# mLSTM attention and an FFN on one core: a new order of the gate steps, own PSUM banks for the first chunks, and the scores weighed in two halves

## The diff under test

The positions of many steps move, among them those of the gates. The first chunks' transposes write into the FFN's first two banks and the first chunks' arguments and scores into two of its other four, for as long as these are not in use; T_OWN and S_OWN count these chunks. Waits for the shared banks are moved accordingly. A small Exp is put ahead of the wait for the arguments in the first chunk behind each group's logarithm. The scores are multiplied into the weights in two instructions of four heads each, `weigh` at position 14 and `weigh2` at 15, where the evacuation of the FFN (`add_part(u, 3)`) stands between them. The split of the gates into a high and a low part gets a second step, `side_b2`. Small loads move from ScalarE's queue to SyncE's, one transpose and its copy move from the start into the first gate group, and a logarithm of one column is issued at ScalarE's start.

```diff
-    "T": (-4, 0), "h": (1, 3), "upd": (1, 6), "hT": (2, 6), "inter": (0, 9), "arg": (0, 11), "score": (0, 13),
-    "T_act": (-4, 1), "qn_act": (-5, 13), "exp": (0, 11), "hn": (2, 0), "r": (1, 15), "hhi": (2, 6),
-    "hlo": (2, 7), "hint": (0, 9), "weigh": (0, 14), "hout": (1, 4), "state": (1, 6), "h_stats": (1, 5),
-    "hs": (1, 8), "x1": (1, 11), "o_stats": (1, 11), "coef": (1, 13), "x_stats": (-5, 8), "q_norm": (-5, 12),
-    "norm": (1, 4), "b2": (2, 0), "h_rstd": (1, 8), "rstd": (1, 11), "kg": (1, 0), "decay": (0, 7), "mask": (0, 11),
-    "x_in": (-5, 0), "c_in": (-5, 4), "v_in": (0, 11), "x_res": (1, 3), "res": (1, 14),
+    "T": (-4, 0), "h": (1, 3), "upd": (1, 5), "hT": (2, 6), "inter": (0, 9), "arg": (0, 11), "score": (0, 13),
+    "T_act": (-4, 1), "qn_act": (-5, 14), "exp": (0, 11), "hn": (2, 3), "r": (1, 14), "hhi": (2, 6),
+    "hlo": (2, 7), "hint": (0, 10), "weigh": (0, 14), "weigh2": (0, 15), "hout": (1, 4), "state": (1, 6),
+    "h_stats": (1, 6), "hs": (1, 8), "x1": (1, 10), "o_stats": (1, 11), "coef": (1, 13), "x_stats": (-5, 11),
+    "q_norm": (-5, 12),
+    "norm": (1, 4), "b2": (2, 1), "h_rstd": (1, 9), "rstd": (1, 11), "kg": (1, 0), "decay": (0, 9), "mask": (0, 11),
+    "x_in": (-6, 13), "c_in": (-5, 5), "v_in": (0, 12), "x_res": (1, 4), "res": (1, 13),
 }
 
 GATE = {
     "G1": (-1, 2), "G1_act": (-1, 2), "G2": (-1, 8), "G2_act": (-1, 9), "lf": (-1, 10), "cum": (-1, 11),
-    "gmax": (-1, 13), "nm": (-1, 13), "side_a": (-1, 14), "side_b": (0, 0), "side_c": (0, 1), "exps": (0, 1),
-    "fl": (0, 3), "rside": (0, 6), "ET": (0, 7), "fac": (0, 7),
+    "gmax": (0, 0), "nm": (-1, 15), "side_a": (0, 0), "side_b": (0, 1), "side_b2": (0, 2), "side_c": (0, 4),
+    "exps": (0, 1), "fl": (0, 3), "rside": (0, 6), "ET": (0, 7), "fac": (0, 7),
 }
 
 FIRST = {
-    "h": 16, "upd": 18, "hT": 36, "inter": 8, "arg": 6, "score": 12, "exp": 9, "hn": 33, "r": 31, "hhi": 37,
-    "hlo": 39, "hint": 17, "weigh": 10, "hout": 18, "state": 22, "h_stats": 22, "hs": 24, "x1": 25, "o_stats": 25,
-    "coef": 29, "norm": 23, "h_rstd": 23, "kg": 17, "decay": 4, "mask": 9, "v_in": 4, "x_res": 16, "res": 28,
-    "b2": 32,
+    "h": 16, "upd": 18, "hT": 36, "inter": 10, "arg": 8, "score": 8, "exp": 12, "hn": 29, "r": 31, "hhi": 37,
+    "hlo": 39, "hint": 22, "weigh": 15, "hout": 18, "state": 19, "h_stats": 21, "hs": 24, "x1": 24, "o_stats": 24,
+    "coef": 27, "norm": 21, "h_rstd": 21, "kg": 17, "decay": 15, "mask": 12, "v_in": 9, "x_res": 17, "res": 32,
+    "b2": 32, "weigh2": 15,
 }
 FIRST_GATE = {
-    "G1": -13, "G1_act": -10, "G2": -10, "G2_act": -9, "lf": -5, "cum": -4, "gmax": -2, "nm": -4, "side_a": -1,
-    "side_b": -1, "side_c": 3, "exps": 2, "fl": 2, "rside": 6, "ET": 5, "fac": 3,
+    "G1": -13, "G1_act": -10, "G2": -10, "G2_act": -7, "lf": -4, "cum": -2, "gmax": -2, "nm": -2, "side_a": -2,
+    "side_b": -2, "side_b2": -2, "side_c": 1, "exps": 4, "fl": 4, "rside": 7, "ET": 5, "fac": 4,
 }
 FIRSTS = 4
 
 
-W1_SLOT, W2_POS, SHIFT_POS = 1, 75, 3
+W1_SLOT, W2_POS, SHIFT_POS = 1, 77, 2
 W2_STEP = 5
 WARM = 16
 
-BIAS_AT, HALVES_AT = (-2, 14), (0, 0)
+BIAS_AT, HALVES_AT = (-2, 14), (0, 5)
...
-        zpsum = [pb(f"zpsum{m}") for m in range(SIDE)]
-        l_const, l_gw, l_bias, l_s1c, l_b1 = sem("l_const"), sem("l_gw"), sem("l_bias"), sem("l_s1c"), sem("l_b1")
+        zall = pb("zpsum", (P, SIDE, 512))
+        zpsum = [zall[:, m, :] for m in range(SIDE)]
...
+        T_OWN = sum(place("T", t) < LAGP for t in range(NS))
+        S_OWN = sum(place("score", c) < LAGP + LAG2 - 8 for c in range(NS))
+        def turn_banks(t):
+            return (ypsum[0], ypsum[1]) if t < T_OWN else (bankA, bankB)
+        def score_banks(c):
+            return zall[:, 0:2, :] if c < S_OWN else bank[:, :, :]
+        def shared(stage, s, pos, at):
+            n = past(stage, s, pos, at)
+            return n if n > (T_OWN if stage == "T" else S_OWN) else 0
...
+        back_to_exp = {min(c for c in range(NS) if place("exp", c) >= gate_place("G2_act", n)) for n in range(NB)}
...
-            i = KT * (s - W1_SLOT) + (pos - 4) // 2
-            return (i,) if pos in (4, 6, 8, 10) and 0 <= i < NJ else ()
+            i, k = divmod(POS * (s - W1_SLOT) + pos - 1, POS // KT)
+            return (i,) if k == 0 and 0 <= i < NJ else ()
 
         def w2_due(s, pos, shift):
 
 
         def shift_due(s, pos, after):
 
-            q, at = divmod(POS * (s - W1_SLOT) + pos - 10 - SHIFT_POS - after, POS)
+            q, at = divmod(POS * (s - W1_SLOT) + pos - 13 - SHIFT_POS - after, POS)
...
+            act.wait_ge(c_ready, 1)
+            act.activation(small[:, 7:8], neghalf[:, 0:1], ACT.Ln, scale=-2.0)
+            def q_norm(t):
+                wait(act, s_["qn_shift"], t + 1)
+                act.activation(x_of(t), x_of(t), ACT.Identity, bias=xnm[:, 0:1], scale=xnm[:, 1:2]
+                               ).then_inc(s_["qn_ready"], 1)
+            q_norm(0)
...
+                        if c in back_to_exp:
+                            act.activation(small[:, 7:8], neghalf[:, 0:1], ACT.Exp)
 
                         wait(act, s_["arg_psum"], c + 1)
                         wait(act, s_["h_psum"], c)
-                        act.activation(dmat[:, :, :, :].rearrange("p e r t -> p e (r t)"), bank[:, :, :], ACT.Relu,
+                        act.activation(dmat[:, :, :, :].rearrange("p e r t -> p e (r t)"), score_banks(c), ACT.Relu,
                                        scale=-1.0).then_inc(s_["d_raw"], 1)
                         act.wait_ge(s_["d_raw"], c + 1)
...
+                        if n == 0:
+                            act.wait_ge(c_s1T, 1)
+                            act.activation(s1c[:, :], bankB[:, 0:KT * NJ], ACT.Copy).then_inc(c_gcopy, 1)
...
-                dve.wait_ge(l_const, 64)
-                dve.tensor_scalar(b2h[:, :], b2h[:, :], 0.5, None, ALU.mult)
+                dve.wait_ge(l_gb, 32)
...
-                        dv = dmat[:, :, :, :].rearrange("p e r t -> p e (r t)")
-                        dve.tensor_tensor(dv, dv, bank[:, :, :], ALU.mult).then_inc(s_["scored"], 1)
+                        d0 = dmat[:, 0, :, :].rearrange("p r t -> p (r t)")
+                        dve.tensor_tensor(d0, d0, score_banks(c)[:, 0, :], ALU.mult)
+                    c = due("weigh2", s, pos)
+                    if c >= 0:
+                        d1 = dmat[:, 1, :, :].rearrange("p r t -> p (r t)")
+                        dve.tensor_tensor(d1, d1, score_banks(c)[:, 1, :], ALU.mult).then_inc(s_["scored"], 1)
...
+                    n = gate_due("side_b2", s, pos)
+                    if n >= 0:
                         dve.drain()
                         dve.scalar_tensor_tensor(out=g_x.bitcast(F32R), in0=g_hi, scalar=m_loneg, in1=g_x,
...
+                if u == 0 and k < 2:
+                    wait(pe, s_[("qT_ready", "kT_ready")[k]], T_OWN)
...
+                    if n == 0 and m < 2:
+                        wait(pe, s_["scored"], S_OWN)
...
                     t = due("T", s, pos)
                     if t >= 0:
                         loaded(pe, l_ec, l_ctx, t)
-                        wait(pe, s_["kT_ready"], past("T", s, pos, "T"))
-                        wait(pe, s_["scored"], past("score", s, pos, "T"))
+                        if t < T_OWN:
+                            wait(pe, s_["kT_ready"], t)
+                        else:
+                            wait(pe, s_["scored"], shared("score", s, pos, "T"))
                         for k in range(KT):
-                            last = pe.transpose(bankB[:, k * P:(k + 1) * P], c_of(t)[:, k * P:(k + 1) * P], ident[:, :])
+                            last = pe.transpose(turn_banks(t)[1][:, k * P:(k + 1) * P], c_of(t)[:, k * P:(k + 1) * P], ident[:, :])
                         last.then_inc(s_["kT_psum"], 1)
                         wait(pe, s_["qn_ready"], t + 1)
-                        wait(pe, s_["qT_ready"], past("T", s, pos, "T"))
-                        wait(pe, s_["g_evac"], gates_past("G2", s, pos, "T"))
+                        if t < T_OWN:
+                            wait(pe, s_["qT_ready"], t)
                         for k in range(KT):
-                            last = pe.transpose(bankA[:, k * P:(k + 1) * P], x_of(t)[:, k * P:(k + 1) * P], ident[:, :])
+                            last = pe.transpose(turn_banks(t)[0][:, k * P:(k + 1) * P], x_of(t)[:, k * P:(k + 1) * P], ident[:, :])
                         last.then_inc(s_["qT_psum"], 1)
...
-                        wait(pe, s_["qT_ready"], past("T", s, pos, "arg"))
-                        wait(pe, hlo_ready, past("hT", s, pos, "arg"))
-                        wait(pe, s_["hint_ready"], past("inter", s, pos, "arg"))
-                        wait(pe, s_["g_evac"], gates_past("G2", s, pos, "arg"))
-                        wait(pe, s_["state_ready"], n_upd[past("upd", s, pos, "arg")])
-                        wait(pe, s_["fac_ready"], gates_past("ET", s, pos, "arg"))
```

(98 more changed lines are left out.)

11 lines of the change are left out of this document (4 added, 7 removed).

## The program it belongs to

```python
def _mlstm_cell(q, k, v, ...):                      # 8 heads of 64
    ifg = jnp.concatenate([q, k, v], axis=-1)
    ig = (ifg @ igate_w.T + igate_b).T
    fg = (ifg @ fgate_w.T + fgate_b).T
    ...
    cs = jnp.cumsum(jax.nn.log_sigmoid(fg), axis=1)
    log_D = where(tril, cs[:, :, None] - cs[:, None, :], -inf) + ig[:, None, :]
    max_log_D = jnp.max(log_D, axis=-1, keepdims=True)
    D_mat = jnp.exp(log_D - max_log_D)
    C = jnp.einsum('hsd,htd->hst', qh, kh) / np.sqrt(DH) * D_mat
    normalizer = jnp.maximum(jnp.abs(C.sum(-1, keepdims=True)), jnp.exp(-max_log_D))
    h = jnp.einsum('hst,htd->hsd', C / (normalizer + EPS), vh)
    ...                                             # layer norm over 512, times ln_scale
x = x + mlstm(_layernorm(x), ctx, ctx, ...)
h = _layernorm(x) * ln_gamma + ln_beta
y = silu(h @ dequant(fc1_q, fc1_scales) + fc1_bias)
x = x + x_residual + 0.5 * (y @ dequant(fc2_q, fc2_scales) + fc2_bias)   # one residual x in all
```

## Baseline

| | before |
|---|---|
| median of 3 runs | 1790.64 us (1790.53 to 1791.07) |
| the profiled execution's own time / its span | 1790.91 us / 1789.1 us |
| TensorE matmul busy | 1694.3 us (95%) |
| VectorE, ScalarE, GpSimd busy | 1358.2 (76%), 1192.0 (67%), 1143.2 us (64%) |
| TensorE busy in 0 to 150 us, in three stretches of 50 us | 31.23, 36.52, 36.51 us |
| granted TensorE clock in the same stretches | 0.77, 0.74, 0.85 |
| TensorE busy in 300 to 600, 600 to 1000 us | 293.01, 389.18 us |
| first matmul of the FFN starts at | 129.30 us |

### Its profile

How to read it: one execution, slowest core, us unless ns; L and a number is a source line. 1 busy time by engine, 2 the same in 40 slices (tenths; PEclk the granted TensorE clock), 3 DMA queues, 4 the chain that set the end, 5 groups by cost and what they waited for, 6 DMA issues and landing times.

```text
span 1789.1 us, 37126 instructions
## 1 busy us (share of the span) xinstructions
PE 1694.3 (95%) x13668; PEld 1273.2 (71%) x13668; DVE 1358.2 (76%) x2993; ACT 1192.0 (67%) x2072; POOL 1143.2 (64%) x994
## 2 busy tenths in 40 slices
PE   6769899999999999999999999999999999999998
PEld 4546676777767777776767777777777767777776
DVE  3577987878887787887778788777878777788754
ACT  4566767667666666767676676767667677666654
POOL 1348776667657666665766666676676766666654
PEclk7779999999999999999999999999999999999999
DMA  4433231221222122131212213122221312212110
GB/s 139 147 102 125 83 119 42 72 84 48 90 60 79 59 84 80 34 107 60 78 60 84 80 36 106 55 79 64 73 82 43 106 48 66 72 50 70 42 47 24
DMA packets 100052, 133.10 MB, mean 74 GB/s; under 512 B 11440, under 2 KB 44272, under 8 KB 99872
## 3 DMA queue, kind: packets, MB, share of 16 engines
q1 hardware_dynamic: 96000, 130.06, 23.4%
q10 hardware_dynamic: 3872, 0.68, 0.2%
HBM read 97.14 MB, written 33.55 MB: 73 GB/s over the span
## 4 chain that ended last, share of the span: by engine, by line
PE 74%; DVE 9%; ACT 5%; POOL 4%; issue 3%; DVEq 3%; ACTq 1%; POOLq 0%
PE zpsum L989 31%; PE ypsum L974 24%; PE bank L1151 4%; PE bank L1135 3%; PE bank L1121 2%; PE bank L1107 2%; PE bank L1079 2%; PE bank L1046 2%; POOL ybuf L443 2%; POOL ylo L426 2%; PE bank L1070 1%; PE bank L1024 1%; DVE dmat L767 1%; PE bank L1030 1%; DVE gate_e L903 1%
## 5 line engine op out<-in xcount | busy, mean ns | idle before, releaser
L426 POOL TENSOR_TENSOR ylo<-ybuf,yhi 128x512 fp32r<-128x512 f32 x256 | 329.2, 1286 | 302.8 <-ACT yhi L546 302.2
L974 PE MATMUL ypsum<-hhi,w 128*128 128x512 f32 x1024 | 447.3, 437 | 32.8 <-DVE ybuf L747 13.7
L443 POOL TENSOR_TENSOR ybuf<-ybuf,vhalf 128x512 f32<-128x512 f32 x256 | 358.2, 1399 | 74.5 <-DVE vhalf L747 73.2
L989 PE MATMUL zpsum<-w2h,yhi 128*128 128x512 f32 x1024 | 401.8, 392 | 3.7 <-POOL ylo L426 3.5
L974 PE MATMUL ypsum<-hlo,w 128*128 128x512 f32 x1024 | 402.7, 393 | 0.0
L989 PE MATMUL zpsum<-w2l,yhi 128*128 128x512 f32 x1024 | 402.1, 393 | 0.0
L989 PE MATMUL zpsum<-w2h,ylo 128*128 128x512 f32 x1024 | 400.5, 391 | 0.0
L532 ACT ACTIVATE ybuf<-ypsum,b1c,s1c 128x512 f32<-128x512 f32 x256 | 198.1, 774 | 258.2 <-PE ypsum L974 172.7
L747 DVE SCALAR_TENSOR_TENSOR ybuf<-ypsum,s1c,ybuf 128x512 f32<-128x512 f32 x256 | 190.9, 746 | 142.4 <-PE ypsum L974 84.2
L974 PEld LDWEIGHTS ypsum<-hhi,w 128*128 128x128 f32 x1024 | 191.9, 187 | 136.7 <-issue 40.6
L747 DVE SCALAR_TENSOR_TENSOR vhalf<-ypsum,s1c,vhalf 128x512 f32<-128x512 f32 x256 | 191.2, 747 | 82.9 <-PE ypsum L974 78.2
(11 more groups left out here) (161 smaller groups left out, 2653.5 us busy)
## 6 DMA issues: line engine op xcount, KB each, us to landing
vaug<-in_ctx_dram SPq DMA_DIRECT2D x64, 256.0 KB, 3.7
xres<-in_x_dram SPq DMA_DIRECT2D x64, 256.0 KB, 2.7
resid_scratch<-xres SPq DMA_DIRECT2D x64, 256.0 KB, 2.1
rin<-resid_scratch SPq DMA_DIRECT2D x64, 256.0 KB, 4.5
out_dram<-rin SPq DMA_DIRECT2D x64, 256.0 KB, 3.3
xin<-in_x_dram SPq DMA_DIRECT2D x60, 256.0 KB, 2.8
cin<-in_ctx_dram SPq DMA_DIRECT2D x60, 256.0 KB, 2.7
early_x<-in_L_ffn_fc_q_dram SPq DMA_DIRECT2D x16, 256.0 KB, 3.9
```

The source lines that it names most:

```text
L426: pool.tensor_tensor(ylo[:, (u - 1) % YD, :], ybuf[:, (u - 1) % 2, :], yhi[:, (u - 1) % YD, :].bitcast(F32), ALU.subtract).then_inc(ylo_re ...
L443: pool.tensor_tensor(ybuf[:, u % 2, :], ybuf[:, u % 2, :], vhalf[:, :], ALU.add).then_inc(v_ready, 1)
L974: last = pe.matmul(ypsum[k % 2][:, :], w1[:, k, j * P:(j + 1) * P], ht[:, n % 2, k, :], start=ht is hhi, stop=ht is hlo)
L989: last = pe.matmul(zpsum[m][:, :], yt, wt[:, j, :], start=j == 0 and wt is w2h and yt.tensor is yhi[:, 0, :].tensor, stop=j == NJ - 1 and ...
```

## A guess before measuring

The prediction took TensorE as the limit in the steady part and latency as what it waits on ahead of the FFN: 1790.6 - 16 - 8 = 1766.6 us, given as 1767 us, range 1752 to 1785 us.

## Measured

New time over old: 0.9845, so faster.

| | after |
|---|---|
| median of 4 runs | 1762.56 us (1761.59 to 1765.65), beside 1790.83 us before (1790.53 to 1791.07) |
| ratio to before | 0.9845, 95% interval 0.9828 to 0.9862 |
| the profiled execution's own time / its span | 1765.65 us / 1763.9 us |
| first matmul of the FFN starts at | 125.11 us (129.30 before) |
| the gates' first matmul of the fifth group starts at | 379.13 us (386.31 before) |

The account below looks back on a forecast made before the run.

Parts of the forecast that it names:

- four waits: Steady part, 290 to 1720 us: TensorE loses 11.9 + 8.1 + 6.9 + 5.4 = 32.3 us, 12 to 15 of each.
- the half: Steady part: the change was given half of TensorE's 32.3 us of waits as gain, 16 us.
- the transposes' wait: Steady part: transposes now wait for the multiplication's second half, so some of their 5.4 us should stay.
- 0.97 us of unexplained time: Steady chain: ScalarE waits for nothing shown, right ahead of its Exp; the change was to move it.
- The strongest way to the other side: Steady part: 56 chunks' transposes each wait 0.6 us for the late second half, 34 us more, ending about 1801 us.
- The stretch ahead of the FFN: First 129 us: TensorE waits on latency; own banks and earlier gate work were to gain 8 us.
- The two waits that the prediction named: Ahead of the FFN: arguments' waits on hlo (5.4 us) go, weighted sums' on qT (5.7 us) mostly.

Follow-up runs that it names:

- the kernel with all four parts back: Changed kernel with old gate-step positions (except first group), one multiplication of the scores, no small Exp, first chunks in shared banks: 1789.65 us, ratio 0.9991.

## Looking back

### Why the prediction was right in its total and wrong in one of its parts

**The time.** 1767 us were predicted, with 1752 to 1785 us as the range, and 1762.56 us were measured. The gain was put at 24 us and was 28.3 us.

**What bounds the steady part.** The prediction said that TensorE is the limit there and loses 32.3 us to four waits, about once for each group of four chunks, and that half of it would go. The same list in the changed kernel has 15.7 us, so 16.6 us went, and a group became shorter by 1.6 us (105.8 to 104.2 us). That TensorE's waits set the length of a group held, and the size fits. But the half was a guess and not a sum over the four waits, so that it fits so well is partly luck: the largest of the waits, for VectorE's evacuation into ybuf, stayed (11.9 and 12.0 us), the transposes' wait nearly vanished where some of it was to stay, and of the three means named, the small Exp, the split multiplication and the moved gate steps, the split did nothing.

**The table load.** The prediction took 0.97 us of unexplained time ahead of ScalarE's Exp as part of the chain, which the small Exp ahead of the wait would move. The trace has a table load of 1.28 us there, and the small Exp puts it into ScalarE's wait for the arguments. With the small Exp alone taken out, the kernel took 1771.21 us, 8.65 us more, and TensorE's wait for ScalarE's evacuation rose from 3.2 to 10.7 us. The Trainium skill, on the page "ScalarE: Activation LUTs", section "What ACT_TABLE_LOAD costs", puts the load at about 1283 ns, and this trace agrees with 1.28 us. The page adds a drain of about 1380 ns to every switch, 2.66 us in all; here the Relu ends at 616.28 us, the load runs from 616.30 to 617.58 us and the Exp begins at 617.60 us, so the switch cost 1.28 us and no more.

**The multiplication in two halves.** The prediction counted the split among what would shorten the waits. This is the step that failed. With one multiplication in its place the kernel took 1759.85 us, no longer than the changed one's 1762.56 us (ratios to before 0.9826 and 0.9845, with intervals that overlap, but each of its four runs is below each of the changed kernel's). VectorE had been late because the gates' scan stood ahead of the multiplication and the gates' masking and splits ahead of the evacuations, not because 1.22 us are too long ahead of an evacuation. VectorE's timeline of one group before shows it, first the scan, the multiplication, the masking and the evacuation into vhalf, then the gates' split into a high and a low part and the evacuation into ybuf:

```profile
621.17 0.48 DVE L886 TENSOR_TENSOR_SCAN gates<-gates,small 128x128 f32<-128x128 f32 x1
...
622.14 1.22 DVE L767 TENSOR_TENSOR dmat<-dmat,bank 128x1024 f32<-128x1024 f32 x1 [0.19 <-issue]
623.28 0.57 DVE L896 TENSOR_SCALAR gates<-gates,cmask 128x128 f32<-128x128 f32 x1
...
624.19 0.75 DVE L747 SCALAR_TENSOR_TENSOR vhalf<-ypsum,s1c,vhalf 128x512 f32<-128x512 f32 x1
625.03 1.37 DVE L903 CAST gate_e<-gates 128x128 fp32r<-128x128 f32 x1
626.47 1.25 DVE L905 SCALAR_TENSOR_TENSOR gates<-gate_e,cmask,gates 128x128 fp32r<-128x128 f32 x1
627.64 0.74 DVE L747 SCALAR_TENSOR_TENSOR ybuf<-ypsum,s1c,ybuf 128x512 f32<-128x512 f32 x1
```

TensorE waits 0.40 us for the multiplication and 0.42 and 0.86 us for the two evacuations. Once the gate steps stand elsewhere, the evacuation comes directly behind the whole multiplication and TensorE doesn't wait for it; with one multiplication and the gate steps at their old places the waits for the multiplication and for that evacuation are there (3.0 and 6.8 us in all), and with the gate steps moved both are gone. One wait stays in each group, of 0.7 us, for the evacuation into ybuf, ahead of which the scan (1.40 us) and the masking (0.54 and 1.02 us) now stand in the changed kernel.

**The gate steps.** Moved in a kernel with one multiplication they bring 4.4 us (1764.23 to 1759.85 us), 0.56 us in each of 11 groups on the mean, less 1.7 us lost ahead of the fifth group. The intervals of the two ratios to before overlap (0.9830 to 0.9863 and 0.9811 to 0.9841), but ten of the eleven groups are shorter. In the kernel with the split they are worth 17.6 us (1780.13 us with the gate steps put back), since at their old places they lie between the two halves; some 4.6 us of it are an estimate of what TensorE lost to a lower granted clock in three groups.

**The strongest way to the other side.** The prediction named it as the second half ending late, with the transposes waiting 0.6 us for it in every chunk. In the changed kernel they waited 0.3 us for it in the whole steady part. But the way is real: with the gate steps at their old places the transposes wait 2.4 us in each group, 29.2 us in all, and the split alone then costs 15.9 us (1780.13 against 1764.23 us). What kept the kernel out of it was that the gate steps moved in the same change. The prediction also said that some of the 5.4 us of the transposes' wait should stay; 0.3 us did.

**The stretch ahead of the FFN.** 8 us were put on banks of their own for the first chunks and on earlier gate work. In the profiled execution the FFN began 4.2 us earlier, and at the fifth group the kernel was 7.2 us ahead. With the first chunks back in the shared banks the kernel took 1770.19 us, 7.6 us more. The two waits that the prediction named went, those of the arguments for hlo (5.4 us) and of the weighted sums for qT (5.7 us), but the scores took up a wait of 8.5 us for the arguments' Relu (0.4 us before). The banks are not its reason, as with the shared banks it is still 6.9 us; in the first chunks the scores now stand at the arguments' own position, which no run tested by itself. The size is right for the stretch up to 390 us; ahead of the FFN alone it was half of it.

**The main cause.** TensorE waited less, in each group of four chunks and ahead of the first ones. Two parts of the change carry the gain: the table load moved into a wait of ScalarE (8.65 us, when taken out alone), and banks of their own for the first chunks (7.6 us, when taken out alone). Together, put into a kernel that has neither and keeps the gate steps at their old places and the one multiplication, they took the time from 1789.65 to 1764.23 us, which is 25.4 us of the 28.3. The moved gate steps add 4.4 us, the split adds nothing, and the rest of the moves together are not to be told from zero (1789.65 us against 1791.25 us before, ratio 0.9991, interval 0.9982 to 1.0000). Why the two main parts are worth more together there than their 16.3 us one by one in the changed kernel stays open. By the profiles most of the difference lies ahead of the fifth group. There the profiled executions also differ in the granted clock, whose mean lies between its levels of 1.2 and 2.4 GHz: from 50 to 75 us it was 0.73 in the changed kernel, 0.93 with the Exp taken out and 0.64 with the shared banks. From 25 to 50 us it was 0.72 or 0.73 in the five kernels with banks of their own, and 0.59, 0.62 and 0.67 in the three with the shared ones. Over whole runs it was 0.976 to 0.978 in the ten of the kernel with all four parts back, and 0.983 to 0.989 in the four of the one that has the small Exp and the own banks besides, while the changed kernel (0.981 to 0.984) and the one with the shared banks alone (0.978 to 0.982) are closer together. So a part of what the banks bring, and of what stays open, may be the clock; no run separates the two. And the start of the FFN in a single profile, 120.7 to 133.0 us over all these kernels, should not be read to better than a few us.

### What to carry to other kernels

When a table-bound function follows another set's function on ScalarE, put a throwaway call of it where ScalarE waits anyhow. As much of the load is hidden as the wait is long, here some 0.95 of 1.40 us, and what stands between the throwaway call and the real one must not load another table (here it was a Relu, ahead of which the traces show no load). When an engine releases something late, look at what stands ahead of the releasing instruction before cutting that instruction in two: cutting it puts everything that lies in between ahead of its second half. Test parts of a change in pairs where they share a stretch of one engine's order, since one part can be harmful by itself and harmless beside another.

### What the runs showed of the hardware

Some of VectorE's small gate instructions take two to three times as long beside an instruction of GpSimd. The scan of 128x128 that gives the gates' maximum took 0.48 us where GpSimd was idle (at 614.50 us with the gate steps at their old places), and 1.40 us beside one of GpSimd's in the changed kernel (VectorE, then GpSimd):

```profile
611.88 1.40 DVE L926 TENSOR_TENSOR_SCAN gates<-gates,small 128x128 f32<-128x128 f32 x1
```

```profile
611.72 1.28 POOL L474 TENSOR_TENSOR ybuf<-ybuf,vhalf 128x512 f32<-128x512 f32 x1
```

VectorE's instruction begins 0.16 us after GpSimd's began and ends 0.28 us after it ended. VectorE's evacuations from PSUM are not stretched: all of them from 262 to 1690 us in the changed kernel take 0.72 to 0.75 us, those that begin beside an instruction of GpSimd as well. The Trainium skill, on the page "SBUF — State Buffer", section "SBUF: two separate sides", describes an exclusive lock on a port pair which VectorE and GpSimd share: whichever starts first holds it for the whole instruction, a GpSimd instruction or a VectorE instruction in a two-port mode or, against a GpSimd instruction that reads SBUF, with two inputs in SBUF. The trace agrees in the two cases above: the scan ends only behind GpSimd's instruction, and the evacuations, which read one of their two tensors from PSUM, keep their 0.75 us.

It can also lengthen a group. Eleven groups of the changed kernel take mostly 104.2 us, but one takes 106.6 us. In that one GpSimd is at work without a break from 1338.59 to 1341.30 us, and VectorE's masking of the gates in that time takes 1.20 us, ending behind the second of three GpSimd instructions, where it took 0.54 us at 613.70 us in another group (VectorE, then GpSimd):

```profile
1338.95 1.20 DVE L936 TENSOR_SCALAR gates<-gates,cmask 128x128 f32<-128x128 f32 x1 [0.47 <-issue]
```

```profile
1339.02 1.06 POOL L490 TENSOR_TENSOR cin<-vaug,fac 128x512 f32<-128x512 f32 x1
```

TensorE waits 1.97 us for the evacuation behind it, in place of 0.7, and then it runs slower. The clock granted from 1342 to 1346 us was 0.58, so for most of that time the lower of the two levels (1.2 GHz), and from 1346 us on it was 1.00 again (TensorE, in that stretch and behind it):

```profile
1342.16 0.50 PE L1015 MATMUL ypsum<-hhi,w 128*128 128x512 f32 x1 [1.97 <-DVE ybuf L782]
...
1343.67 0.63 PE L1032 MATMUL zpsum<-w2h,ylo 128*128 128x512 f32 x1
...
1347.16 0.40 PE L1032 MATMUL zpsum<-w2h,ylo 128*128 128x512 f32 x1
```

So of the 2.4 us by which the group is longer, some 1.3 us are the wait, and TensorE is busy for 1.4 us more than in the group before (104.53 and 103.13 us). The clock doesn't fall each time: with the gate steps at their old places TensorE waits 2.4 to 2.6 us in each of twelve groups, and three of them show it; with the small Exp taken out it waits 1.87 us once and the group keeps 1.00.

The kernel with one multiplication has no such group in its profile, and that is what sets the two apart in the steady part (103.8 against 104.0 us as the mean of 11 groups). The split isn't the reason: the kernel with the split and the shared banks has none either, and its mean is 103.8 us as well. The changed kernel's profile is that of the slowest of its four runs, 3.1 us above their median.
